# Probabilities times V in two blocks of 256 queries, and another order of the first transfers

### What is the reference?

```python
def attention(x, W_qkv, b_qkv, W_out, b_out):      # B, S, D, H, Hd = 4, 1024, 128, 16, 8
    slopes = 2.0 ** (8.0 * arange(0, -H, -1) / H)
    q, k, v = heads(x @ W_qkv.T + b_qkv)
    scores = einsum('bhqd,bhkd->bhqk', q, k) / sqrt(Hd)
    bias = -slopes[:, None, None] * abs(pos[None, :] - pos[:, None])
    probs = softmax(scores + bias[None], axis=-1)
    out = einsum('bhqk,bhkd->bhqd', probs, v)
    return merge_heads(out) @ W_out.T + b_out

x = layernorm(x + attention(x, ...))
x = layernorm(x + shared_expert(x) + routed_experts(x, top 8 of 64))
```

### What was edited?

`p_t_v` is done in two blocks, of queries 0 to 255 and 256 to 511 of the step's 512: the first between the first and second scores of a step, the second where the whole block was, between the third and the fourth. `take_u` moves from the start of a step to ahead of the last exponential of the step before. The first maxima are transposed after the first sweep's tile 19 instead of after its tile 23. In SyncE's order at the start, parts 4 and 5 and the first maxima go ahead of the pieces of the second group's stack, and two of the next group's corrections go ahead of part 7.

```diff
--- before.py
+++ after.py
@@ -446,6 +446,17 @@
                 sp.dma_start(corr_add[:, h, 7 * 128:8 * 128], a["corr_add"][(n % 4) * HG + h, :, :]
                              ).then_inc(corr_ld[h], 16)
 
+            def next_corr(n, h):
+
+                sp.wait_ge(a_free, a_entry["tile", 32 * n + 19 + 4 * h] + 1)
+                load_corr(n + 1, h)
+
+            def late_part_out(j):
+                sp.wait_ge(low_p, j - 3)
+                sp.wait_ge(parts_out[j % 2], parts_count(j - 2))
+                for c in range(NPART):
+                    part_to_dram(j, c)
+
             def max_rows_in(j):
 
                 for r in range(2):
@@ -515,15 +526,17 @@
                 for c in range(NPART):
                     part_to_dram(j, c)
             load_rows(1)
+
+
+            for j in (4, 5):
+                late_part_out(j)
+            sp.wait_ge(st_free, b_entry["max", 0] + 1)
+            max_rows_in(0)
             for x in range(LOADS):
                 load_piece(1, x)
-            sp.wait_ge(st_free, b_entry["max", 0] + 1)
-            max_rows_in(0)
-            for j in (4, 5, 7):
-                sp.wait_ge(low_p, j - 3)
-                sp.wait_ge(parts_out[j % 2], parts_count(j - 2))
-                for c in range(NPART):
-                    part_to_dram(j, c)
+            for h in range(2):
+                next_corr(0, h)
+            late_part_out(7)
             sp.wait_ge(v_taken, 2 * B)
             load_rows(2)
 
@@ -533,12 +546,9 @@
                     u_out_of((s - 10) // 8)
                 if s % 8 == 6 and s >= 14:
                     den_back((s - 14) // 8)
-
-                for h in range(HG):
-                    k = 32 * n + 19 + 4 * h
-                    if s == 16 * n + 2 * h and n + 1 < NG:
-                        sp.wait_ge(a_free, a_entry["tile", k] + 1)
-                        load_corr(n + 1, h)
+                h = s % 16 // 2
+                if s % 2 == 0 and h < HG and n + 1 < NG and not (n == 0 and h < 2):
+                    next_corr(n, h)
                 if s == 15:
                     load_late()
                 if s % 4 == 3 and 19 <= s < 19 + 4 * N_CHUNK:
@@ -691,19 +701,23 @@
                                             start=True, stop=True)
                 last.then_inc(st_full[kh], 1)
 
-            def p_t_v(s):
+            def p_t_v(s, half):
 
                 n, qh, t = step_of(s)
-                if t == 0 and s:
-                    pe.wait_ge(u_taken, s // 8)
-                if s % 16 == 0:
-                    pe.wait_ge(v_staged, n + 1)
-                pe.wait_ge(diag_done, s + 1)
-                pe.wait_ge(st_free, st_done(s, HG - 1))
+                if half == 0:
+                    if t == 0 and s:
+                        pe.wait_ge(u_taken, s // 8)
+                    if s % 16 == 0:
+                        pe.wait_ge(v_staged, n + 1)
+                    pe.wait_ge(diag_done, s + 1)
+                    pe.wait_ge(st_free, st_done(s, HG - 1))
+                at = slice(256 * half, 256 * half + 256)
                 for h in range(HG):
-                    last = nc.tensor.matmul(bank_u[32 * h:32 * h + 32, :], v_stage[:, n % 2, key_tile(s, h), h, :],
-                                            probs[:, s % NP_SLOTS, h, :], start=t == 0, stop=t == 7)
-                last.then_inc(pv_done, 1)
+                    last = nc.tensor.matmul(bank_u[32 * h:32 * h + 32, at], v_stage[:, n % 2, key_tile(s, h), h, :],
+                                            probs[:, s % NP_SLOTS, h, at], start=t == 0 and half == 0,
+                                            stop=t == 7 and half == 1)
+                if half:
+                    last.then_inc(pv_done, 1)
 
             def project_out(c, psum, done):
 
@@ -728,7 +742,7 @@
             others = []
             for j in range(4, 2 * B):
                 others += [lambda j=j: project_qk(j), lambda j=j: project_v(j)]
-            for _ in range(4):
+            for _ in range(5):
                 others.pop(0)()
             pe.wait_ge(ld_ident, 32)
             pe.wait_ge(act_chain, 6)
@@ -737,20 +751,24 @@
                 tile_near(k)
                 if k % 2 and others:
                     others.pop(0)()
-            pe.wait_ge(act_chain, 2 + 2 * B)
-            pe.wait_ge(v_taken, 2 * B)
-            transpose_max(0)
+                if k == 19:
+
+                    pe.wait_ge(act_chain, 2 + 2 * B)
+                    pe.wait_ge(v_taken, 2 * B)
+                    transpose_max(0)
 
             for s in range(NSTEP):
                 tiles = tiles_of_step(s)
                 scores(s, 0)
+                if s >= LAG:
+                    p_t_v(s - LAG, 0)
                 scores(s, 1)
                 if tiles:
                     tile_far(tiles[0])
                     tile_near(tiles[0])
                 scores(s, 2)
                 if s >= LAG:
-                    p_t_v(s - LAG)
+                    p_t_v(s - LAG, 1)
                 scores(s, 3)
                 j = max_of_step(s)
                 if j is not None:
@@ -761,7 +779,8 @@
                 for c in pr_of_step(s):
                     project_chunk(c)
             for s in range(NSTEP - LAG, NSTEP):
-                p_t_v(s)
+                for half in range(2):
+                    p_t_v(s, half)
             for c in pr_of_step(NSTEP):
                 project_chunk(c)
             pe.wait_ge(u_taken, NJ)
@@ -962,9 +981,9 @@
                     act.wait_ge(parts_out[(s + 3) % 2], parts_count(s + 3))
                 elif s == NP_SLOTS - 1:
                     act.wait_ge(part_6_out, 16 * 2 * NPART)
-                if s % 8 == 2 and s >= 10:
-                    take_u((s - 10) // 8)
                 for i in range(HG):
+                    if i == HG - 1 and s % 8 == 1 and s >= 9:
+                        take_u((s - 9) // 8)
                     g = key_tile(s, i) // 4
                     units_of[g] += 1
                     act.wait_ge(st_full[g], units_of[g])
```

### Where does the old version spend its time?

How to read it: one execution, slowest core, us unless ns; L and a number is a source line. 1 busy time by engine, 2 the same in 40 slices (tenths; PEclk the granted TensorE clock), 3 DMA queues, 4 the chain that set the end, 5 groups by cost and what they waited for, 6 DMA issues and landing times. The chain is left out here.

```text
span 1227.2 us, 25604 instructions
## 1 busy us (share of the span) xinstructions
PE 1132.7 (92%) x7816; PEld 577.9 (47%) x7816; DVE 1035.3 (84%) x1996; ACT 920.2 (75%) x1741; POOL 409.2 (33%) x587
## 2 busy tenths in 40 slices
PE   6569999999999999999999865999999989999994
PEld 3223333333333333333333243677777756777773
DVE  3669999999999999999999539678777788777887
ACT  6348888888888888888888855666666667666665
POOL 3512335433333333333323235233333222333330
PEclk9769999999999999999999977999999999999998
DMA  5853443323232333323220010000100000000011
GB/s 162 220 148 81 120 116 89 94 76 95 68 103 79 91 77 90 86 84 87 75 73 26 28 32 1 22 21 27 27 23 25 27 12 26 27 21 27 27 56 35
DMA packets 74199, 79.88 MB, mean 65 GB/s; under 512 B 27636, under 2 KB 59252, under 8 KB 73588
## 3 DMA queue, kind: packets, MB, share of 16 engines
q1 hardware_dynamic: 73244, 77.94, 23.5%
q10 hardware_dynamic: 864, 0.79, 0.2%
HBM read 60.87 MB, written 17.04 MB: 63 GB/s over the span
## 5 line engine op out<-in xcount | busy, mean ns | idle before, releaser
L1120 DVE CUSTOM_DVE_ANT_0 junk<-ring_a,corr_add_sb 128x1024 bf16<-128x1024 f32 x512 | 602.2, 1218 | 42.7 <-PE ring_a L658 27.9
L973 ACT ACTIVATE probs<-banks 128x512 f32<-128x512 f32 x1024 | 536.9, 603 | 95.4 <-PE banks L688 92.2
L1390 POOL TENSOR_TENSOR probs<-probs,corr_mul_sb 128x256 f32<-128x256 f32 x256 | 187.1, 731 | 444.1 <-ACT probs L973 443.5
L688 PE MATMUL banks<-stack 60*128 60x128 bf16 (+3 forms) x1792 | 316.0, 290 | 9.4 <-ACT probs L973 6.0
L704 PE MATMUL banks<-probs,v_stage 128*32 128x512 f32 x2048 | 274.3, 608 | 2.5
L688 PEld LDWEIGHTS banks<-stack 60*128 60x128 bf16 x1792 | 129.4, 94 | 286.8 <-ACT probs L973 258.5
L1036 ACT ACTIVATE hid<-banks 128x512 f32<-128x512 f32 x264 | 157.9, 598 | 130.9 <-PE banks L833 130.9
L1278 DVE TENSOR_TENSOR hid_w<-banks,hid 128x512 f32<-128x512 f32 x256 | 177.3, 693 | 87.5 <-ACT hid L1036 83.3
L645 PE MATMUL ring_a<-stack 58*128 58x512 bf16 x512 | 201.2, 395 | 22.7 <-DVE row_max L1120 15.6
L658 PE MATMUL ring_a<-stack 58*128 58x128 bf16 (+2 forms) x1280 | 203.2, 257 | 0.0
L1283 DVE TENSOR_TENSOR hid_lo<-hid_w,hid_hi 128x512 fp32r<-128x512 f32 x264 | 182.2, 690 | 0.1
(11 more groups left out here) (120 smaller groups left out, 904.6 us busy)
## 6 DMA issues: line engine op xcount, KB each, us to landing
stack<-k_dram SPq DMA_DIRECT2D x94, 96.0 KB
stack<-k_dram SPq DMA_DIRECT2D x31, 288.0 KB
u_dram<-part_raw SPq DMA_DIRECT2D x32, 256.0 KB, 2.4
w_raw<-in_w_pairs SPq DMA_DIRECT2D x64, 128.0 KB, 2.0
stack<-q_dram SPq DMA_DIRECT2D x30, 192.0 KB
stack<-q_dram SPq DMA_DIRECT2D x90, 64.0 KB
corr_add_sb<-in_corr_add SPq DMA_DIRECT2D x64, 64.0 KB, 2.8
stack<-in_k_rows SPq DMA_DIRECT2D x32, 120.0 KB
```

The lines of the kernel that those rows point to most:

```text
L688: last = nc.tensor.matmul(banks[:, entry % 3, 128 * lo:128 * lo + width], stack[64 * kh:64 * kh + ROWS_B, n % 3, kc:kc + 128], stack[64 * ...
L973: nc.scalar.activation(probs[:, s % NP_SLOTS, i, :], banks[:, b_entry["st", s, i] % 3, :], ACT.Exp).then_inc(st_free, 1)
L1120: nc.vector.tensor_tensor_reduce(out=junk[:, entry % 2, :], in0=ring_a[:, entry % 2, :], in1=corr_add[:, h, 896 - 128 * qt:896 - 128 * qt ...
L1390: nc.gpsimd.tensor_tensor(blk, blk, mul, ALU.mult).then_inc(diag_done, 1)
```

### How long did it take before?

| what | before |
|---|---|
| median of 3 runs | 1226.92 us (1225.87 to 1227.5) |
| the profiled execution, its own time | 1229.0 us |
| its span in the profile | 1227.2 us |
| TensorE busy | 1132.7 us (92%) |
| VectorE busy | 1035.3 us (84%) |
| ScalarE busy | 920.2 us (75%) |
| GpSimd busy | 409.2 us (33%) |
| mean granted clock of TensorE | 0.964 |

### Did it help?

Slower: a run takes 0.84% more time than it did.

| what | before | after |
|---|---|---|
| median | 1227.02 us (1225.87 to 1227.5, 4 runs) | 1238.3 us (1236.5 to 1238.74, 4 runs) |
| ratio | | 1.0084, 95% interval 1.0066 to 1.0101 |
| span of the profiled execution | 1227.2 us | 1237.0 us |
| TensorE busy | 1132.7 us | 1151.4 us (93%) |
| VectorE busy | 1035.3 us | 1040.0 us (84%) |

The kernel became slower by 0.84%. The clock is the same, and so is the expert part: from the last projection of attention to the end, 512.3 us before (it starts at 714.93 us) and 512.4 us after (724.63 us). So the 9.8 us lie in attention. There the starts of the V blocks (`p_t_v`) give the pace: from step 12 to step 242, counted from 0, it is 571.5 us before and 584.8 us after, 13.4 us more. Step 12 comes 1.3 us sooner than before, and what follows step 242 takes 2.4 us less; so 3.7 us come back.

A forecast was written before the change was run, and what follows sets the result against it. The prediction took a loop of waits through TensorE's order to bound attention, and VectorE after the change. 14 us of VectorE's idle time plus 5 us at the start made 19 us, giving 1208 us, range 1193 to 1230 us.

The forecast's parts named there:

- The loop: Attention step: V block, fourth scores, their exponential, next step's third scores follow in TensorE's order and set the 2.40 us step.
- the forecast 1.9 us: Attention step: with only one half block in the chain of waits, that chain falls to about 1.9 us.
- VectorE would set the pace: Attention steps: after halving the V block, VectorE's two tiles, about 2.3 us a step, become the limit.
- 0.15 us a step: TensorE in attention: estimated cost of doing four weight loads, filling and draining twice, to fit into 0.31 us of waiting.
- The 14 us: Attention, 160 to 700 us: of VectorE's 23 us of idle time, 14 us were expected back.
- The wait of 0.52 us for a tile: One attention step: VectorE waits 0.52 us for a tile behind the V block; halved, at most 0.5 us of V work.
- The way to slower: Attention: first and second scores no longer overlap, TensorE limits, 0.1 us on each of 256 steps, about 1250 us; slower 0.23.
- The start: Start of the kernel: VectorE's waits of 3.01 us for maxima and 4.07 us for the correction; 5 of 7 us saved.

### Why was the prediction wrong?

**The main cause.** TensorE's own work became the limit, because it now turns twice a step from score products to V products and back. With the two half blocks one behind the other, and all else as changed, the kernel took 1227.48 us, the time of the kernel before within 0.1%; with the first of them moved between the first and second scores it takes 1238.3 us. A half block that stands alone holds TensorE for 0.57 us, so two take 1.14 us; the two together take 1.00 us. That is 0.14 us more a step. A score product uses one half of TensorE's rows, a row group, and products on different groups run side by side. A stretch of score products takes 0.54 to 0.56 us where each row group has two products in turn, and 0.76 us where one group has three: 0.22 us for each and an estimated 0.10 us that is left over, which a second stretch brings once more. That makes about 0.24 us more a step, and by the same sum the step before had about 0.2 us of slack: 0.99 us for the block, five products in turn at 0.22 us and 0.10 us for the stretch make 2.19 us of 2.39 us. After the change two blocks, five products and two stretches make 2.44 us, and 2.44 to 2.45 us is what most steps measure.

Over 230 steps of the middle the V blocks took 13.4 us more. In 223 of these steps the loss is 0.05 us each on average, 11.1 us together; seven long ones, of about 3.6 us before, lost the other 2.2 us, and for these no run shows the cause.

**The loop: right, but that is no gain.** The prediction took the step before for a loop of the V block, the fourth scores, their exponential and the next step's third scores, which halving the block would shorten. The runs bear that out. In the kernel before, a step without first-sweep tiles, with much less to compute, took the same 2.39 us, with TensorE and ScalarE each waiting for the other in it (0.47 and 0.33 us); after the change such a step took 2.01 us. When the key tiles came in an order that needs less of TensorE, the kernel before stayed at 1228.78 us against 1228.25 us, and the third scores merely waited 0.52 us for the exponential where they had waited 0.31 us. Whether the loop itself fell to the forecast 1.9 us stays open: TensorE's own work in a step without tiles (two half blocks, three products in turn, two stretches) makes 2.00 us by the sum above, an estimate.

**VectorE would set the pace: wrong, the step that failed.** The prediction put the added work at 0.15 us a step and held that against the 0.31 us that the third scores waited, so that TensorE would not become the limit. Both sizes were off. The 0.15 us are about what the second entry into the V products costs, 0.14 us, but the second stretch of score products, about 0.10 us, was not counted. And the 0.31 us was the idle time of the weight loads: score products loaded before were still running for part of it, so that by the sum of the step only about 0.2 us was free. So TensorE set the pace, at 2.44 us a step, and not VectorE. The 14 us that were to come back from VectorE's idle time did not: from 160 to 700 us it was busy 515.10 us where it had been busy 516.93 us. The wait of 0.52 us for a tile, on which that gain leaned, was one of few. The trace before lists 19 waits of VectorE for a tile in that stretch, 6.4 us in all; after the change it lists 56, 16.5 us in all.

**That TensorE was the limit was then shown by taking work from it.** In three steps of four the five products in turn became four, when the key tiles came in an order that puts successive scores on different row groups. The amount of work stayed the same, and the changed kernel fell from 1238.3 to 1212.69 us, with mostly 1.12 us from block to block where 1.12 and 1.33 us had alternated. The same edit gave the kernel before nothing (1228.78 against 1228.25 us).

**The way to slower: right in kind, wrong in its cause.** The prediction named TensorE as the limit if things went badly, at about 1250 us, but blamed the first and second scores, which would no longer run side by side. With the first half block moved behind the second scores, so that they do, most steps stayed at 2.44 us and the kernel took 1241.82 us. Between two V blocks it counts how many products fall on the busier row group, three in one stretch and two in the other, and that is the same in both orders.

**The start: 5 us expected, nothing clear of noise measured.** The new order of the first transfers alone gave 1227.29 against 1228.25 us, a ratio of 0.9996 (0.9987 to 1.0006), so at most about 1.6 us by that interval. In the changed kernel the waits for the first maxima (3.01 us) and for the correction (4.07 us) did go. In their place VectorE waits 3.20 us for the pieces of the second group, which are now issued later, and it begins the first tile of the first sweep at 41.11 instead of 37.21 us, behind a projection that was moved ahead of it. The prediction had named the late pieces but not counted them at their size, and had not seen the projection.

The Trainium skill states in "TensorEngine Tiling (Array Packing)", section Key Properties, that a change of the tiling mode drains TensorE. The runs agree in kind: 0.57 us twice for half blocks apart, 1.00 us for both together.

### What carries over to other kernels?

A wait of one engine in a loop can be shortened by cutting the block that stands in it, but each cut that makes TensorE change between score products on half the rows and products on all rows is paid in TensorE's own time, here about 0.24 us a cut (0.14 us measured at the block and an estimated 0.10 us for the stretch): sum that against the slack of the matmul stream, not of the weight loads. Then ask what the limit is next, and take from that: here the change alone lost 11 us and a better balance of the row groups alone brought nothing, while both together brought 1.3%.

### What did the runs show of the hardware?

The order in which score products start is not always that of the program, by which the kernel before was described. In the changed kernel `tile_far` (L655) stands ahead of `tile_near` (L668), and yet a step's timeline has

```profile
403.92 0.28 PE L668 MATMUL ring_a<-stack 58*128 58x256 bf16 x1
...
404.14 0.38 PE L655 MATMUL ring_a<-stack 58*128 58x512 bf16 x1
```

The far tile started 0.22 us behind the near one, as its row group was still taken by the scores before it, while the other group was free. The Trainium skill has matmuls in strict order of the program in "TensorE: Matmul & The Clock Gate", section The mechanism; these records differ, and the measurement decides here. This order fits the length of the stretches, which goes by the busier row group's share: 0.56 us with two products of 512 columns in turn, 0.76 us with three.
